# Second pair's spreads, squares and layer 1 ahead of most of the first pair's layer 2, one lookup bank's fold moved between engines, and parts of the tail moved into TensorE's waits

## The chip, the cores and the metric

The kernel runs on the 8 cores of one Trainium2 chip. Each core takes 128 of the 1024 samples and runs the same program on them; no core waits for another. The metric is the device time of the slowest core in microseconds (us), lower is better. TensorE, VectorE, ScalarE and GpSimd are the engines; profile rows call them PE, DVE, ACT and POOL, and SP is the engine that issues transfers. A name ending in q is an engine's own sequencer.

## What is computed

A compressed interaction network of three layers on 24 embedded features of width 16, then a three-layer perceptron. Cut to what matters:

```python
e = stack([tbl_f[ids[:, f]] for f in range(24)], axis=1)      # [1024, 24, 16]
X0 = Xk = e
for W in (W0, W1, W2):                                         # 64 outputs each
    Wr = W.reshape(24, H_prev, 64)
    Xk = einsum('bfd,bhd,fho->bod', X0, Xk, Wr)
    outs.append(Xk.sum(axis=2))
z = concatenate(outs, axis=1)                                  # [1024, 192]
h = concatenate([z, dense_ctx], axis=1)
h = maximum(h @ W_top1 + b_top1, 0)
h = maximum(h @ W_top2 + b_top2, 0)
y = h @ W_top3
```

## The kernel before

It is written engine by engine: each of the blocks for sync, gpsimd, tensor, vector and scalar is one stream in the order written, and counting semaphores join them. An instruction that waits holds up everything behind it on its engine.

**Embedding.** Eleven tables are gathered by GpSimd's indirect transfers. The thirteen small ones lie in SBUF and are looked up in four banks: TensorE picks a group of rows by a one-hot matmul (line 625), VectorE masks them (`keep_rows`, 849 to 857), and the masked rows are summed by VectorE's reduction (`add_rows`, 859: banks 0 and 3) or by GpSimd's folds (`fold_rows`, `last_fold`, 405 to 419: banks 1 and 2). The sums count up `rows_found` and `rows_summed`.

**Split and fills.** `split` (754) cuts each half of the features into three bf16 parts, TensorE transposes them (`transpose_parts`, 499), and ScalarE (first half) or VectorE (second half) copies them into `x0_parts`, in four pieces k of 32 samples by 16 dimensions. Pieces 0 and 1 are the first pair, 2 and 3 the second. A fill (510) is two matmuls, one for each half of a PSUM bank, that spreads some features over the partitions: "by_f" fills are copied into `x0_by_f` by ScalarE, "left" fills are copied by ScalarE too, and "right" fills are multiplied by their left factor by VectorE (`square`, 780). `BANK_OF` (276) gives each fill's bank, and a fill waits until the fill before it in its bank has been used. While TensorE waits for the second half's parts it runs `keep_warm` matmuls on zeros (609).

**Layers.** `layer1` (522) multiplies the squares with the weights into x1; `copy_x1` takes it to SBUF; `spread_x1` (533) spreads x1 over the partitions for j = 0 and 1; VectorE multiplies the spread with four or five quads of features (`product`, 796) out of PSUM, GpSimd the one or two others from ScalarE's copy (`copy_spread`, 982). `layer2` (555) contracts each quad's product. All this is done for the first pair and then for the second; the second pair's fills are mixed in between the first pair's layer-2 quads. ScalarE's block lists its copies in one fixed order (1048 to 1107), and fills are counted as copied in that order.

**Tail.** x2 is copied by ScalarE and transposed by groups of samples (575), `interact` (584) multiplies it with block-diagonal features that GpSimd makes (`block_diagonal`, 441), from `embedded_df`, which goes through DRAM and back; `sum_z1` and `sum_z3` sum over the dimension and the features; the top layers follow (731 to 750).

## Time and profile before

| what | us |
|---|---|
| three runs shown: median, lowest, highest | 89.24, 88.88, 89.8 |
| the profiled execution's own time | 88.99 |
| its span on the slowest core, from first to last instruction | 87.2 |
| spans of the eight cores | 84.5 to 87.2 |
| TensorE busy in the span | 69.1 |
| VectorE, GpSimd, ScalarE busy | 51.3, 39.7, 36.3 |

The profiled execution is one of the program's, seen on its slowest core, core 1. Timeline rows give start, duration, engine and line, the operation with what it writes and reads, and in brackets how long the engine stood idle before it and what ended that. Matmuls are pipelined: a row's duration holds the last one's way through the array, so the next may start before it ends.

### The profile page before, as it was taken

To read this page: it belongs to the slowest core of one execution; us is meant where nothing else is said; L and a number is where in the kernel's file an instruction comes from. 1 tells how busy PE (TensorE), PEld (TensorE's weight loads), DVE (VectorE), ACT (ScalarE), POOL (GpSimd) and SP (SyncE) were. 2 spreads that over 40 slices of the span, in tenths; PEclk is the share of its full clock that TensorE was granted. 3 is DMA by queue.
4 is the path that set the end of the run, shared out by engine and by line. 5 is a ranking of instruction groups with operands and counts; after the bars stand their busy time and mean duration, and the time that the engine had idled before them with its cause. 6 is when DMAs were issued, how large, how long until landed. Compare 5 with 4: busy or idle time off the path is not lost.

```text
span 87.2 us, 1415 instructions; the slowest of 8 cores (84.5 to 87.2 us)
## 1 busy us (share of the span) xinstructions
PE 69.1 (79%) x492; PEld 34.7 (40%) x492; DVE 51.3 (59%) x108; ACT 36.3 (42%) x91; POOL 39.7 (45%) x45
## 2 busy tenths in 40 slices
PE   0006149977797999699879999977999999899981
PEld 0001049934135442233222323211333644599970
DVE  5789915959485754199677759009999700141220
ACT  0420663207900945398625134569930300540411
POOL 1377887835840191074599400008999950000000
PEclk9999999999659999999999999999999999999999
DMA  0444430405023521124910000000000000000000
GB/s 9 82 81 113 108 93 8 100 4 180 11 90 39 83 49 32 43 72 65 313 17 8 0 0 0 0 0 0 0 0 8 0 0 4 0 0 8 0 0 0
DMA packets 7891, 3.53 MB, mean 41 GB/s; under 512 B 4514, under 2 KB 7548, under 8 KB 7884
## 3 DMA queue, kind: packets, MB, share of 16 engines
q1 hardware_dynamic: 6750, 2.87, 13.6%
q10 hardware_dynamic: 782, 0.48, 2.2%
q0 software_dynamic: 352, 0.09, 1.6%
q8 instruction: 4, 0.07, 0.3%
q14 instruction: 3, 0.02, 0.1%
HBM read 3.24 MB, written 0.20 MB: 39 GB/s over the span
## 4 chain that ended last, share of the span: by engine, by line
PE 65%; ACT 11%; DVE 8%; issue 8%; DMA 5%; SPq 0%; DVEq 0%; ACTq 0%
PE x_ps L570 18%; PE x_ps L527 7%; PE x_ps L518 5%; PE spread_ps L542 5%; PE x_ps L625 5%; DMA ident<-in_identity 5%; ACT x_by_f L962 4%; DVE squares L793 4%; PE x_ps L612 4%; PE x_ps L604 3%; PE spread_ps L518 2%; ACT x_parts L962 2%; ACT x_spread_sb L962 2%; PE spread_ps L618 2%; PE x_ps L506 2%
## 5 line engine op out<-in xcount | busy, mean ns | idle before, releaser
L816 DVE TENSOR_TENSOR products<-x_by_f,spread_ps 128x1024 f32<-128x1024 f32 x17 | 19.8, 1216 | 5.1 <-issue 4.3
L570 PE MATMUL x_ps<-products,w_sb 128*64 128x512 f32 x72 | 17.7, 596 | 0.0
L466 POOL TENSOR_TENSOR pool_products<-x_by_f,x_spread_sb 128x1024 f32<-128x1024 f32 x5 | 11.8, 2368 | 12.3 <-ACT x_spread_sb L962 10.0
L518 PE MATMUL x_ps<-x_parts,selects 128*64 128x512 bf16 x64 | 11.2, 386 | 2.2 <-ACT x_by_f L962 1.3
L393 POOL DMA_INDIRECT embedded<-in_tbl,ids_sb x11 | 10.6, 963 | 5.2 <-issue 2.7
L962 ACT ACTIVATE x_by_f<-x_ps 128x512 f32<-128x512 f32 x18 | 9.8, 600 | 4.0 <-PE x_ps L518 4.0
L518 PEld LDWEIGHTS x_ps<-x_parts,selects 128*64 128x64 bf16 x64 | 3.6, 108 | 13.8 <-issue 4.9
L444 POOL TENSOR_TENSOR block_x<-grouped_x,mask 128x1536 f32<-128x1536 f32 x2 | 5.7, 2841 | 5.3 <-DMA grouped_x<-x_groups 5.3
L618 PE MATMUL spread_ps<-products,ones 128*128 128x512 bf16 (+1 forms) x4 | 1.9, 529 | 7.2 <-DVE products L888 6.9
L570 PEld LDWEIGHTS x_ps<-products,w_sb 128*64 128x64 f32 x72 | 5.2, 136 | 5.5 <-issue 3.4
L527 PE MATMUL x_ps<-squares,w_sb 96*64 96x512 f32 (+2 forms) x24 | 7.3, 596 | 0.0
L962 ACT ACTIVATE x_spread_sb<-spread_ps 128x512 f32<-128x512 f32 (+2 forms) x7 | 5.5, 782 | 3.5 <-PE spread_ps L542 2.1
L625 PE MATMUL x_ps<-products 125*128 125x128 f32 (+1 forms) x20 | 4.4, 407 | 2.9 <-issue 2.9
L518 PE MATMUL spread_ps<-x_parts,selects 128*64 128x512 bf16 x24 | 4.7, 408 | 1.9 <-ACT x_by_f L962 0.6
L570 PE MATMUL x_ps<-pool_products,w_sb 128*64 128x512 f32 x24 | 6.0, 592 | 0.0
L625 PEld LDWEIGHTS x_ps<-products 125*128 125x128 f32 x20 | 4.2, 303 | 3.5 <-issue 3.5
L542 PE MATMUL spread_ps<-x_sb,select 64*128 64x512 f32 x16 | 4.6, 637 | 0.7 <-issue 0.7
L962 ACT ACTIVATE x_by_f<-spread_ps 128x512 f32<-128x512 f32 x6 | 3.1, 593 | 4.3 <-PE spread_ps L518 4.3
L854 DVE TENSOR_TENSOR products<-x_ps,low_mask 128x128 f32<-128x128 f32 (+4 forms) x6 | 2.0, 390 | 3.9 <-issue 2.9
L962 ACT ACTIVATE inter<-x_ps 128x512 f32<-128x512 f32 (+3 forms) x5 | 2.6, 515 | 4.0 <-PE x_ps L518 4.0
L962 ACT ACTIVATE x<-x_ps 128x256 f32<-128x256 f32 x4 | 2.1, 625 | 5.0 <-PE x_ps L570 5.0
L944 DVE COPY grouped_x<-spread_ps 128x256 f32<-128x256 f32 x1 | 0.4, 425 | 6.4 <-PE spread_ps L579 6.4
(125 smaller groups left out, 111.3 us busy)
## 6 DMA issues: line engine op xcount, KB each, us to landing
top_sb<-in_top SPq DMA_DIRECT2D x1, 512.0 KB, 4.5
products<-in_tbl ACTq DMA_DIRECT2D x6, 78.1 KB
products<-in_tbl SPq DMA_DIRECT2D x7, 62.5 KB
w_sb<-in_w SPq DMA_DIRECT2D x1, 384.0 KB, 3.5
top_z<-in_top SPq DMA_DIRECT2D x1, 256.0 KB, 3.9
w_sb<-in_w SPq DMA_DIRECT2D x7, 32.0 KB, 2.2
x_groups<-embedded_df SPq DMA_DIRECT2D x1, 192.0 KB, 1.9
grouped_x<-x_groups SPq DMA_DIRECT2D x1, 192.0 KB, 3.6
```

Source lines behind the costliest of these rows:

```text
L393: nc.gpsimd.indirect_dma_start(out=embedded[:, PLACES.index(f), :], out_offset=None, in_=tables[f], in_offset=bass.IndirectOffsetOnAxis(ap ...
L444: nc.gpsimd.tensor_tensor(block_x0[:, g, 1:, :], grouped_x0[:, g, :].unsqueeze(3).broadcast_to(shape), mask[:].unsqueeze(1).unsqueeze(1).b ...
L466: nc.gpsimd.tensor_tensor(both(pool_products[:, n % POOL_RING]), pair_columns(x0_by_f[:, i, :], c), both(x1_spread_sb[:, spread % 2]), ALU ...
L518: mm = nc.tensor.matmul(fill_bank(n)[columns], selects[:, SELECTS.index((kind, which)), columns], x0_parts[:, k * BANK:(k + 1) * BANK], st ...
L527: mm = nc.tensor.matmul(x1_ps[u * HIDDEN:(u + 1) * HIDDEN, bank, :], w0_sb[0:rows, group, :], squares[0:rows, group, k * BANK:(k + 1) * BANK],
L542: nc.tensor.matmul(spread_ps[:, j, u, :], select[own, j, :], x1_sb[own, c, :], start=True, stop=True).then_inc(x1_spread, 1)
L570: mm = nc.tensor.matmul(x2_ps[u * HIDDEN:(u + 1) * HIDDEN, c, :], w1_sb[:, j, i, :], of_i[:, u, :], start=(j == 0 and i == order[0]), stop ...
L612: nc.tensor.matmul(bank, warm[:, 0:P], warm[:, P:], start=True, stop=True)
L618: nc.tensor.matmul(high_banks[:, columns], ones[:], spread_ids[:, columns], start=True, stop=True).then_inc(ids_spread, 1)
L625: mm = nc.tensor.matmul(lookup_banks[bank][:, n * rows * DIM:(n + 1) * rows * DIM], one_hot[0:HIGH, at * P:(at + 1) * P], tables_sb[at], s ...
L816: nc.vector.tensor_tensor(both(products[:, n % RING]), x0, both(spread_ps[:, j]), ALU.mult).then_inc(products_made, 1)
L962: return nc.scalar.activation(dst, src, ACT.Copy)
```

## The change

Five things change places; no arithmetic is added but that one sum is done by another engine's operation.

- Lookup bank 2 is summed by VectorE's `add_rows(2)`, right behind bank 3, where GpSimd folded it in three steps.
- ScalarE copies `embedded` to `embedded_df`, where GpSimd did. GpSimd's mask columns and first block-diagonal product move behind its products for the first pair.
- One warming matmul fewer (7 for 8); the fourth early fill takes another bank and stands behind the wait for the masked lookups. `BANK_OF` is a written-out list.
- TensorE issues all twelve of the first pair's layer-1 fills ahead of its layer 1, waits less often for layer 2 in between, and has the second pair's layer 1 and first spread ahead of more of the first pair's layer 2; VectorE's squares and ScalarE's copies follow that order.
- In the tail, all interactions of piece 1 go into the middle of the last layer-2 block, and three of the four z1 products of the first top layer go ahead of the last transposes, in banks that are free by then.

```diff
-WARM_PARTS, WARM_SPLIT = 6, 8
+WARM_PARTS, WARM_SPLIT = 6, 7
-        z3_banks = [x1_ps[:, 1], x2_ps[:, 0]]
-        mlp1_banks = [spread_ps[:, 0, 0], spread_ps[:, 0, 1], x1_ps[:, 0], spread_ps[:, 1, 0]]
+        z3_banks = [spread_ps[:, 0, 0], spread_ps[:, 0, 1]]
+        mlp1_banks = [x1_ps[:, 1], x1_ps[:, 0], x2_ps[:, 0], spread_ps[:, 1, 0]]
-        BANK_OF = ([1, 2, 3, 1] + [n % 6 for n in range(len(FIRST_FILLS))] + ...
+        BANK_OF = (1, 2, 3, 0) + (0, 1, 2, 3, 4, 5, 6, 0, 1, 2, 4, 3) + (6, 5, 6, 4, 7, 4, 6, 7) + (4, 6) + (7, 6) * 9
 # gpsimd
-            pool.wait_ge(masked_made, kept_until(2))
-            fold_rows(2, 3, slice(0, 4), slice(4, 8))
-            fold_rows(2, 4, slice(0, 2), slice(2, 4))
-            last_fold(2, 5, 0, 1)
...
-            nc.gpsimd.tensor_copy(embedded_df[:], embedded[:].rearrange("p f d -> p d f")).then_inc(x0_permuted, 1)
...
-            block_diagonal(0)
             products_of(0, 0)
             products_of(0, 1)
+            mask_columns()
+            block_diagonal(0)
             reduce_z1(0)
 # tensor
-            for of in EARLY_FILLS:
+            for of in EARLY_FILLS[0:3]:
                 fill(*of)
             pe.wait_ge(masked_made, kept_until(3))
+            fill(*EARLY_FILLS[3])
             keep_warm(WARM_SPLIT, x1_ps[:, 1])
             transpose_parts(1, 0)
             transpose_parts(1, 1)
-            for k in (0, 1):
+            for of in FIRST_FILLS[0:5]:
+                fill(*of)
+            for k in (2, 3):
                 pe.wait_ge(parts_copied[k], 2)
-            for of in FIRST_FILLS[0:8]:
+            for of in FIRST_FILLS[5:12]:
                 fill(*of)
...
+            fill(*MIDDLE_FILLS[3])
+            pe.wait_ge(x1_copied, 1)
             pe.wait_ge(select_ready, 1)
             spread_x1(0, 0)
-            for of in MIDDLE_FILLS[2:4]:
-                fill(*of)
+            fill(*MIDDLE_FILLS[4])
             spread_x1(0, 1)
...
-            layer2(0, 0, 1, 2)
-            for of in MIDDLE_FILLS[6:8]:
-                fill(*of)
-            layer2(0, 0, 2, 3)
-            for of in LAST_FILLS[0:2]:
-                fill(*of)
-            layer2(0, 0, 3, 4)
-            for of in LAST_FILLS[2:4]:
-                fill(*of)
-            layer2(0, 0, 4, 5)
+            fill(*MIDDLE_FILLS[7])
+            layer2(0, 0, 1, 3)
+            for of in LAST_FILLS[0:4]:
+                fill(*of)
+            layer2(0, 0, 3, 5)
...
-            for of in LAST_FILLS[14:16]:
-                fill(*of)
-            layer2(0, 1, 4, 5)
-            spread_x1(1, 0)
-            for of in LAST_FILLS[16:20]:
-                fill(*of)
-            layer2(0, 1, 5)
+            layer2(0, 1, 3, 4)
+            spread_x1(1, 0)
+            for of in LAST_FILLS[14:16]:
+                fill(*of)
+            layer2(0, 1, 4, 5)
+            for of in LAST_FILLS[16:18]:
+                fill(*of)
+            layer2(0, 1, 5)
+            for of in LAST_FILLS[18:20]:
+                fill(*of)
             spread_x1(1, 1)
...
-            layer2(1, 1)
-
-            interact(1, range(CHUNK_G // 2))
+            layer2(1, 1, 0, 3)
+            interact(1, range(CHUNK_G))
+            layer2(1, 1, 3)
+            pe.wait_ge(z1_copied, 1)
...
+            for m in range(M1 - 1):
+                top1_of_z1(m)
             transpose_groups(1, 0)
             transpose_groups(1, 1)
-            interact(1, range(CHUNK_G // 2, CHUNK_G))
 # vector
+            add_rows(2)
             split(1)
...
-            square(0, 2)
-            square(0, 3)
+            for group in (0, 1):
+                square(group, 2)
+                square(group, 3)
             product(0, 1, 0)
-            square(1, 2)
-            square(1, 3)
-            product(0, 1, 1)
             square(2, 2)
             square(2, 3)
-            product(0, 1, 2)
-            product(0, 1, 3)
+            for i in range(1, dve_quads(0, 1)):
+                product(0, 1, i)
 # scalar
+            copy(embedded_df[:], embedded[:].rearrange("p f d -> p d f")).then_inc(x0_permuted, 1)
...
+            copy_by_f(2, 0)
             copy_x1(0)
+            copy_by_f(2, 1)
+            copy_by_f(3, 0)
             copy_spread(0, 0)
-            for i in (2, 3):
-                for k in (0, 1):
-                    copy_by_f(i, k)
+            copy_by_f(3, 1)
             copy_spread(0, 1)
```

**TensorE from the first pair's second spread on.** An `x_ps<-x_parts,selects` row is fills (two matmuls each), a `products,w_sb` or `pool_products,w_sb` row a quad of layer 2, `squares,w_sb` layer 1, `spread_ps<-x_sb,select` a spread. Before:

```order
L542 MATMUL spread_ps<-x_sb,select 128x512 x2
L518 MATMUL x_ps<-x_parts,selects 64x512 x2
L570 MATMUL x_ps<-products,w_sb 64x512 x2
L518 MATMUL x_ps<-x_parts,selects 64x512 x2
L570 MATMUL x_ps<-products,w_sb 64x512 x2
L518 MATMUL x_ps<-x_parts,selects 64x512 x4
L570 MATMUL x_ps<-products,w_sb 64x512 x2
L518 MATMUL x_ps<-x_parts,selects 64x512 x4
L570 MATMUL x_ps<-pool_products,w_sb 64x512 x2
```

And in the changed kernel:

```order
L534 MATMUL spread_ps<-x_sb,select 128x512 x2
L510 MATMUL x_ps<-x_parts,selects 64x512 x4
L562 MATMUL x_ps<-products,w_sb 64x512 x2
L510 MATMUL x_ps<-x_parts,selects 64x512 x2
L562 MATMUL x_ps<-products,w_sb 64x512 x4
L510 MATMUL x_ps<-x_parts,selects 64x512 x8
L562 MATMUL x_ps<-pool_products,w_sb 64x512 x2
L562 MATMUL x_ps<-products,w_sb 64x512 x2
L510 MATMUL x_ps<-x_parts,selects 64x512 x4
```

Two quads stand in a row and four fills of the second pair behind them, where a quad stood behind every one or two fills.

**TensorE around the second pair's first spread.** Before:

```order
L518 MATMUL x_ps<-x_parts,selects 64x512 x4
L570 MATMUL x_ps<-products,w_sb 64x512 x2
L542 MATMUL spread_ps<-x_sb,select 128x512 x2
L518 MATMUL x_ps<-x_parts,selects 64x512 x8
L570 MATMUL x_ps<-products,w_sb 64x512 x2
L542 MATMUL spread_ps<-x_sb,select 128x512 x2
L570 MATMUL x_ps<-products,w_sb 64x512 x4
```

And in the changed kernel:

```order
L562 MATMUL x_ps<-products,w_sb 64x512 x2
L534 MATMUL spread_ps<-x_sb,select 128x512 x2
L510 MATMUL x_ps<-x_parts,selects 64x512 x4
L562 MATMUL x_ps<-products,w_sb 64x512 x2
L510 MATMUL x_ps<-x_parts,selects 64x512 x4
L562 MATMUL x_ps<-products,w_sb 64x512 x2
L510 MATMUL x_ps<-x_parts,selects 64x512 x4
L534 MATMUL spread_ps<-x_sb,select 128x512 x2
L562 MATMUL x_ps<-products,w_sb 64x512 x4
```

The spread is one quad and two fills earlier, and the first pair's last two quads stand between the last six fills.

**ScalarE around the first pair's spreads.** `x_sb` is the copy of x1, the two `x_spread_sb` rows of 512 the halves of the first spread, the row of 1024 the second spread. Before:

```order
L962 ACTIVATE x_by_f<-x_ps 128x512 x2
L962 ACTIVATE x_sb<-x_ps 128x512
L962 ACTIVATE x_spread_sb<-spread_ps 128x512 x2
L962 ACTIVATE x_by_f<-x_ps 128x512 x4
L962 ACTIVATE x_spread_sb<-spread_ps 128x1024
```

And in the changed kernel:

```order
L956 ACTIVATE x_by_f<-x_ps 128x512 x3
L956 ACTIVATE x_sb<-x_ps 128x512
L956 ACTIVATE x_by_f<-x_ps 128x512 x2
L956 ACTIVATE x_spread_sb<-spread_ps 128x512 x2
L956 ACTIVATE x_by_f<-x_ps 128x512
L956 ACTIVATE x_spread_sb<-spread_ps 128x1024
```

Two fills are copied between x1 and the first spread, and only one between the two spreads.

## Rows read from the trace of the kernel before

**Rows 1.** The page's first line.

```profile
span 87.2 us, 1415 instructions; the slowest of 8 cores (84.5 to 87.2 us)
```

**Rows 2.** Span and granted clock of the cores, median of die 0.

```profile
die 0 (median of its cores): 86.8 us, clock 0.980
```

**Rows 3.** Windows of core 1: length, PE, PEld, DVE, ACT, POOL busy, clock, DMA.

```profile
25.00:26.00 1.00, 1.00 (x4) 0.35 (x3) 0.90 (x3) 0.00 (x0) 0.00 (x0) 0.52 0.52 187
...
35.00:62.00 27.00, 24.17 (x128) 7.76 (x128) 17.68 (x19) 15.65 (x28) 11.83 (x10) 1.00 0.16 42
```

**Rows 4.** TensorE's timeline, 22 to 36 us.

```profile
22.65 0.64 PE L518 MATMUL spread_ps<-x_parts,selects 128*64 128x512 bf16 x2 [0.56 <-ACT x_by_f L962]
23.22 3.24 PE L612 MATMUL x_ps<-warm 128*128 128x512 bf16 x8
26.39 1.00 PE L506 MATMUL x_ps<-ident_bf,parts 64*36 64x64 bf16 x32
27.93 1.05 PE L518 MATMUL spread_ps<-x_parts,selects 128*64 128x512 bf16 x8 [0.54 <-DVE x_parts L776]
...
35.59 1.22 PE L542 MATMUL spread_ps<-x_sb,select 64*128 64x512 f32 x4 [0.73 <-issue]
```

**Rows 5.** VectorE's timeline.

```profile
16.04 0.33 DVE L764 CAST parts<-embedded 128x192 bf16<-128x192 f32 x1
...
21.56 0.97 DVE L864 TENSOR_REDUCE embedded<-products 128x48 f32<-128x480 f32 x1
23.84 0.94 DVE L764 CAST parts<-embedded 128x192 bf16<-128x192 f32 x1 [1.30 <-POOL embedded L418]
...
25.61 0.36 DVE L770 TENSOR_TENSOR parts<-rest,parts 128x192 bf16<-128x192 f32 x1
27.07 1.45 DVE L776 COPY x_parts<-x_ps 36x512 bf16<-36x512 bf16 x4 [1.09 <-PE x_ps L506]
29.08 1.28 DVE L793 TENSOR_TENSOR squares<-x_by_f,spread_ps 96x512 f32<-96x512 f32 x2 [0.56 <-PE spread_ps L518]
...
58.96 10.27 DVE L816 TENSOR_TENSOR products<-x_by_f,spread_ps 128x1024 f32<-128x1024 f32 x9 [4.31 <-issue]
```

**Rows 6.** ScalarE's timeline.

```profile
20.09 2.03 ACT L962 ACTIVATE x_parts<-x_ps 36x512 bf16<-36x512 bf16 x4 [3.16 <-PE x_ps L506]
...
28.38 1.08 ACT L962 ACTIVATE x_by_f<-spread_ps 128x512 f32<-128x512 f32 x2 [4.34 <-PE spread_ps L518]
...
34.89 0.60 ACT L962 ACTIVATE x_sb<-x_ps 128x512 f32<-128x512 f32 x1 [0.29 <-PE x_ps L527]
```

**Rows 7.** GpSimd's timeline.

```profile
22.04 0.28 POOL L418 TENSOR_TENSOR embedded<-products 128x48 f32<-128x48 f32 x1
...
23.77 0.82 POOL L434 COPY embedded_df<-embedded 128x384 f32<-128x384 f32 x1
```

**Rows 8.** The chain of waits in order of time: start, us, what.

```profile
52.42 0.86 PE x_ps L570 x4
53.28 0.43 PE x_ps L518 x4
...
54.57 0.86 PE x_ps L527 x4
...
81.24 0.22 PE x_ps L732 x2
```

**Rows 9.** TensorE's fills of 36 to 62 us as one group, then its timeline.

```profile
L518 PE MATMUL x_ps<-x_parts,selects 128*64 128x512 bf16 x52 | 9.0, 387 | 2.2 <-ACT x_by_f L962 1.3 <-DVE squares L793 0.9
...
59.42 0.90 PE L518 MATMUL x_ps<-x_parts,selects 128*64 128x512 bf16 x4 [1.08 <-ACT x_by_f L962]
...
62.16 1.94 PE L570 MATMUL x_ps<-products,w_sb 128*64 128x512 f32 x8
...
75.12 0.88 PE L579 MATMUL spread_ps<-ident,x 128*128 128x128 f32 x4 [0.41 <-ACT x L962]
...
77.69 2.90 PE L604 MATMUL x_ps<-inter,w_sb 128*64 128x64 f32 x47
```

More of the change, by code:

```diff
@@ L612, in keep_warm, with top1_of_z1 @@
                     nc.tensor.matmul(bank, warm[:, 0:P], warm[:, P:], start=True, stop=True)
+            def top1_of_z1(m):
+                nc.tensor.matmul(mlp1_banks[m][:, 0:SAMPLES], top1_z1_dense[:, m * P:(m + 1) * P], z1_dense[:],
+                                 start=True, stop=False)
             pe.wait_ge(warm_cleared, 1)
@@ L646, in _ @@
             layer1(0, 1)
-            for of in FIRST_FILLS[8:12]:
+            for of in MIDDLE_FILLS[0:2]:
                 fill(*of)
@@ L685, in _ @@
             layer1(0, 3)
+            layer2(0, 1, 0, 1)
             for of in LAST_FILLS[8:10]:
[L687 to L689 removed]
                 fill(*of)
@@ L692, in _ @@
             layer1(1, 3)
-            layer2(0, 1, 2, 3)
+            for of in LAST_FILLS[10:12]:
+                fill(*of)
+            layer2(0, 1, 1, 3)
+            layer1(2, 2)
+            layer1(2, 3)
             for of in LAST_FILLS[12:14]:
@@ L727, in _ @@
             sum_z3(0)
-            pe.wait_ge(z1_copied, 1)
             sum_z3(1)
-            for m in range(M1):
-                nc.tensor.matmul(mlp1_banks[m][:, 0:SAMPLES], top1_z1_dense[:, m * P:(m + 1) * P], z1_dense[:],
-                                 start=True, stop=False)
+            top1_of_z1(M1 - 1)
             for c in range(PAIRS):
@@ L760, in split @@
                 wait_gathered(dve, half)
-                dve.wait_ge(rows_found, half + 1)
+                dve.wait_ge(rows_found, 3 if half else 1)
                 if half:
-                    dve.wait_ge(rows_summed, 2)
+                    dve.wait_ge(rows_summed, 1)
                 nc.vector.tensor_copy(own[0], whole).then_inc(rest_step, 1)
@@ L1051, in _ @@
                 copy_by_f(0, k)
+            for half in range(HALVES):
+                wait_gathered(act, half)
+            act.wait_ge(rows_found, 3)
+            act.wait_ge(rows_summed, 1)
+            copy(embedded_df[:], embedded[:].rearrange("p f d -> p d f")).then_inc(x0_permuted, 1)
             for k in (0, 1):
@@ L1074, in _ @@
             copy_x1(1)
-            for k in (2, 3):
-                copy_by_f(2, k)
+            copy_by_f(2, 2)
+            copy_by_f(2, 3)
             copy_spread(1, 0)
```

33 lines of the change are left out of this document (11 added, 22 removed).

## Prediction

> **What bounds the kernel now.** I read the page first, then the spans of the cores, TensorE's timeline on the slowest core, the chain of waits, and the other engines' timelines where TensorE waits. The profiled execution took 88.99 us with a span of 87.2 us on core 1 [rows 1], so 1.8 us lie around the span; the median of the three runs shown is 89.24 us, 0.25 above this execution. I count on core 1 and take the differences from 88.99.
>
> Two stretches are to be seen. Up to 26.39 us the kernel is a latency chain: tables, lookups, split, transposes, with TensorE warming or waiting. I call 26.39, the start of the second half's transposes [rows 4], the mark. From there on TensorE carries the time: from 35 to 62 us it is busy 24.17 of 27 us at full granted clock [rows 3], its fills wait 2.2 us in all [rows 9], and there is little else on the chain than its units: 0.86 for a quad of layer 2 or a pair of layer-1 matmuls, 0.43 for two fills [rows 8]. So the change can win in two ways only: an earlier mark, or fewer waits after it.
>
> **The front, to the mark.** Three things stand ahead of the mark: VectorE's split, the fourth early fill, and the warming matmuls.
>
> The split. VectorE ends its reduction of lookup bank 3 at 22.53 (21.56 + 0.97), but starts the cast at 23.84, when GpSimd's second fold releases it (the first, of bank 1, ended at 22.32) [rows 5, 7]. The change gives bank 2 to VectorE as a second reduction, of 384 elements. No row has it: bounded by the 480-element row it costs between 0.78 (in proportion) and 0.97; I take 0.85, as most of the row's time goes with the elements. With 0.14 for issue and semaphores the cast then starts near 23.5, a gain of only 0.3. More comes from the cast itself: in the second half it took 0.94, and GpSimd's copy to `embedded_df` (23.77, 0.82) ran in the same stretch; in the first half the same cast took 0.33 [rows 5, 7]. That copy goes to ScalarE, so I take 0.33. The rest of the split (24.78 to 25.97) stays 1.19: parts at about 25.05 in place of 25.97.
>
> The Trainium skill, "VectorE: DVE Perf Modes", section "Rules for kernel authors", speaks against this part: it calls tensor_reduce VectorE's slowest operation, never faster than one element a cycle, and advises to restructure it off a hot path. By its 0.96 GHz the new reduction would be 0.40 us, an estimate from that page, and the parts 0.45 earlier still; the row at 2.0 ns an element is twice as slow as that, so the measurement decides.
>
> The fill. The fourth early fill waited 0.56 for ScalarE's copy out of its bank and started at 22.65 [rows 4]. It now takes another bank and needs the fourth piece of parts, copied at 22.12 (20.09 + 2.03) [rows 6], and the lookups masked, which they are by 21.56 [rows 5]: it starts at 22.17, 0.48 earlier.
>
 With one less (0.4) and the fill 0.48 earlier, the mark is 0.9 earlier, 25.5, if the clock falls as before. If it does not fall, warming ends before 24, and the parts set the mark at 25.05 + 0.05: 1.3 earlier. So this term is 0.9 to 1.3; I take 0.9, as the fall is in the median core of die 0 (clock 0.980) [rows 2].
>
> ScalarE's new copy costs nothing: at worst the 0.82 it took on GpSimd [rows 7], and ScalarE is idle for 4.34 us from 24.04 [rows 6]. GpSimd's mask and first block-diagonal product move behind its first three products; they are needed only for the interactions near 68.
>
> **From the mark to the first spread.** Before: first fill at mark + 1.54, spread at mark + 9.20 (35.59) [rows 4]. Now the first fill waits for one piece copied, not two; the four copies take 1.45, a pitch of 0.34 [rows 5], so it starts at mark + 1.2. Twelve fills at 0.215, of which one waits 0.2 for the first square (0.68, pitch 0.60) [rows 5], are issued by 3.95; three layer-1 pairs and three fills follow without a wait, since the six squares then run ahead of them: 3 x 0.86 + 3 x 0.215, and 0.17 for the last matmul's way through the array (0.387 a matmul against 0.215 from one to the next) [rows 8, 9], make x1 at 7.35. The fourth middle fill and the copy of x1 (0.60) [rows 6] bring the spread to 8.07. Gain 1.1.
>
> **From there to the second pair's layer 2.** Here most of that 1.1 is given back. VectorE's first half-product starts 1.23 after the spread, at 9.3. Its second half waits for ScalarE's copy of that half, and ScalarE must now first copy a fill that TensorE issues behind the spread (issued 9.2, ended 9.6, copied 10.25), so it comes at 10.85, 0.8 late. With 0.6 for it and 1.14 for each of the other four products the fifth ends near 16.05. TensorE, early, waits for products one, two and three: 0.5, 0.5, 0.3. Then it issues four fills of the second pair; they alternate between two banks, so the fourth waits for the first square, which now stands behind all five products: square done at 16.65, a wait of 1.35. Layer 1 runs on with waits of 0.4 and 0.4 for two more squares, and the second pair's spread must wait 0.8 for the copy of x1, with no work put into that wait: it starts near mark + 29.3. ScalarE then copies two fills ahead of the spread, so VectorE's nine products (10.27) start at mark + 33.0, where they started at 32.57 (58.96) [rows 5]; they still stay ahead of TensorE, which needs the last of them near mark + 45.4 and gets it at 43.3. The 1.08 wait at 59.42 [rows 9] shrinks to 0.3 + 0.3. Adding the units, the second pair's layer 2 starts at mark + 35.4; before, it was 35.77 (62.16) [rows 9]. Gain 0.4. Its ends: 1.1 if nothing is given back, and a loss of 0.6 if each of the ten waits named here is 0.1 longer than I have it.
>
> **The tail.** Three of the four z1 products of the top layer (0.22 each, 0.67) [rows 8] go into TensorE's wait for ScalarE's x2 copy, of which 0.41 was idle before [rows 9]. But piece 1's interactions leave it: ten groups took from 76.00 (75.12 + 0.88) to 77.69 [rows 9], 0.17 each, so its four groups are 0.7, of which one half stood in that wait and the other behind the transposes, where it covered the copy of the groups. Now all four are on the path ahead of the wait, and the copy of the groups is waited for bare, about 0.15; the next interactions start 0.7 + 0.15 - 0.35 = 0.5 later, while the z1 products save 0.62 (0.67 less 0.05 of waiting for z3). Net gain 0.1, between -0.3 and +0.5.
>
> **Sum.** 0.9 + 0.4 + 0.1 = 1.4: 88.99 - 1.4 = 87.6 us.
>
> **Rivals.**
> The change doesn't do what it says: the reordering of layer 1 before layer 2 gains nothing and the waits take the tail's 0.1 too. For it: TensorE was nearly full already [rows 3], and the new order takes the layer-2 cover away ahead of the fills. Against: the units add up to 0.4 with those waits in. Only the front is left, and if the waits take half of that too, the time is 88.1 to 88.7.
>
> A larger gain: the clock falls on no core and VectorE's products start without the 0.8. Front 1.3, middle 1.1, tail 0.3: 86.3 us. Against it: the fall on die 0 [rows 2], and ScalarE's order, which is fixed.
>
> Slower: VectorE becomes the bound of the second pair's layer 1. The place is the fourth fill, which waits for a square behind five products (5 x 1.14, from 10.27 for nine [rows 5]); TensorE cannot go around it, and second-pair layer 1, x1, spread and products all move with it one for one. I have 1.35 of wait there. From 2.3 us more, two products' time, the gain of 1.4 and 1% are gone; with three products' time, 3.4, it is 91.0 us. For it: ScalarE's copies and the spread copies now interleave, and each late copy delays a product. Against: by then the inputs of products three to five are long copied.
>
> **How the numbers follow.** A measurement tells about 1% from no change: below 88.35 is faster, above 90.13 slower. Forecast 0.54, no gain in the middle 0.24, larger gain 0.09, slower 0.13. The forecast's cases lie from 87.0 to 88.3 and are faster, with the larger gain 0.61 after a share of 0.02 is taken for its upper edge; the second rival's are the same, with a share of the slower one's that stops short: 0.27; slower 0.12. The range, 86.4 to 89.2, takes in both ends of the front's and the tail's bounds and the second rival.
>
> **What would show it.** Right: the second cast at 0.33 and the second transposes 0.9 to 1.3 earlier on the slowest core; first spread 8.1 after them; one wait of over 1 us at the second pair's fourth fill, for a square; the second pair's layer 2 about 35.4 after the mark; the rest of the span near 60.3 from the mark (60.8 before). Wrong: the cast still near 0.9, a mark as late as before, or layer 2 of the second pair at 35.8 or more after the mark. A clock that falls after the mark, not ahead of it, would break the sum.

## The result, and the profile after

The changed kernel takes 88.34 us in the median of 22 runs (87.62 to 88.61), the kernel before 89.51 in the median of 22 (88.74 to 95.44); the ratio is 0.9894 with an interval of 0.9856 to 0.9933. The ratio leaves out executions in which one die ran slower than the other, so it is not the quotient of the medians. By it the change gains 1.1%, 0.95 us, small but clear of 1.0; forecast was 1.4 us and 87.6 us. The profiled execution of the changed kernel took 88.0 us, 0.99 less than that of before.

First the page's head and the spans of the cores, of the changed kernel:

```profile
span 86.0 us, 1410 instructions; the slowest of 8 cores (82.9 to 86.0 us)
...
core 0: 86.0 us, clock 0.980
core 1: 85.5 us, clock 1.000
```

The span of the slowest core is 1.2 us shorter than in [rows 1]. It is core 0 now, the only one whose clock fell; I read core 1, as before, whose clock did not fall. Of its 27 us from 35 to 62 TensorE is busy 24.52, against 24.17 [rows 3]: a little denser, no more.

TensorE's timeline on core 1 of the changed kernel (start, duration, and in brackets the idle time and what ended it):

```profile
22.54 0.41 PE L510 MATMUL spread_ps<-x_parts,selects 128*64 128x512 bf16 x2 [0.17 <-ACT x_parts L956]
22.88 1.68 PE L604 MATMUL x_ps<-warm 128*128 128x512 bf16 x7
24.88 1.00 PE L498 MATMUL x_ps<-ident_bf,parts 64*36 64x64 bf16 x32 [0.31 <-DVE parts L765]
26.13 1.05 PE L510 MATMUL spread_ps<-x_parts,selects 128*64 128x512 bf16 x8 [0.24 <-DVE x_parts L771]
...
33.21 1.22 PE L534 MATMUL spread_ps<-x_sb,select 64*128 64x512 f32 x4 [0.71 <-ACT x_sb L956]
...
41.79 0.41 PE L510 MATMUL x_ps<-x_parts,selects 128*64 128x512 bf16 x2 [1.13 <-DVE squares L788]
...
54.40 1.13 PE L534 MATMUL spread_ps<-x_sb,select 64*128 64x512 f32 x4 [0.69 <-ACT x_sb L956]
...
57.29 1.02 PE L562 MATMUL x_ps<-products,w_sb 128*64 128x512 f32 x4
58.45 0.90 PE L510 MATMUL x_ps<-x_parts,selects 128*64 128x512 bf16 x4
59.28 1.13 PE L534 MATMUL spread_ps<-x_sb,select 64*128 64x512 f32 x4
60.34 1.94 PE L562 MATMUL x_ps<-products,w_sb 128*64 128x512 f32 x8
...
74.02 0.87 PE L571 MATMUL spread_ps<-ident,x 128*128 128x128 f32 x4
75.07 0.27 PE L584 MATMUL spread_ps<-block_x,grouped_x 128*64 128x104 f32 x1 [0.18 <-DVE grouped_x L939]
...
76.44 2.96 PE L596 MATMUL spread_ps<-inter,w_sb 128*64 128x64 f32 x48
79.33 0.49 PE L608 MATMUL spread_ps<-z_dense,top_z_dense 80*128 80x128 f32 x2
79.80 0.91 PE L732 MATMUL x_ps<-z,top_z 128*128 128x128 f32 x6
```

The mark is at 24.88, 1.5 us ahead of [rows 4], and on the slowest core (0) at 25.20, 1.2 ahead. Counted from the mark, the first spread is at 8.33 (9.20 before), the wait of over 1 us forecast for the second pair's fourth fill stands at 16.91 (the row at 41.79), the second pair's layer 2 starts at 35.46 (35.77 in [rows 9]), and the rest of the span is 60.66 us (60.81 before). So only 0.15 of the gain lies behind the mark, and the mean over all eight cores of the mark is 23.9, 1.2 less than the 25.1 of before. How steady this ruler is shows from core to core: in either kernel the time from mark to end agrees within 0.1 us on all cores whose clock stood at full level there.

VectorE on the same core:

```profile
21.52 1.68 DVE L859 TENSOR_REDUCE embedded<-products 128x48 f32<-128x480 f32 x2
23.29 0.33 DVE L759 CAST parts<-embedded 128x192 bf16<-128x192 f32 x1
...
24.47 0.36 DVE L765 TENSOR_TENSOR parts<-rest,parts 128x192 bf16<-128x192 f32 x1
...
35.93 0.69 DVE L804 TENSOR_TENSOR products<-x_by_f,spread_ps 128x512 f32<-128x512 f32 x1 [0.80 <-ACT x_spread_sb L956]
...
58.00 10.27 DVE L811 TENSOR_TENSOR products<-x_by_f,spread_ps 128x1024 f32<-128x1024 f32 x9 [3.93 <-issue]
```

The cast takes 0.33 where it took 0.94 [rows 5], and the second reduction, 0.80 by itself, adds 0.71 to the 0.97 of the first. The idle 0.80 at 35.93 is the late copy of the spread's second half, as forecast. The nine products start 33.12 after the mark, forecast at 33.0.

### The profile page after: what moved, and what is told of

It is laid out like the page before. It is cut to its first block, busy times and chain, and to the rows that moved or that the text cites. A ratio compares the mean times of both kernels' runs of the same rounds, so it can differ in the third digit from the quotient of the medians.

```text
span 86.0 us, 1410 instructions; the slowest of 8 cores (82.9 to 86.0 us)
## 1 busy us (share of the span) xinstructions
PE 69.1 (80%) x490; PEld 35.1 (41%) x491; DVE 49.9 (58%) x109; ACT 36.0 (42%) x92; POOL 37.5 (44%) x41
## 4 chain that ended last, share of the span: by engine, by line
PE 61%; ACT 12%; DMA 9%; issue 7%; DVE 7%; SPq 2%; DVEq 0%; ACTq 0%
PE x_ps L562 17%; DMA products<-in_tbl 9%; PE x_ps L622 5%; PE x_ps L510 5%; PE x_ps L519 5%; ACT x_by_f L956 4%; PE spread_ps L534 4%; PE x_ps L604 3%; PE spread_ps L596 3%; DVE products L811 3%; PE spread_ps L510 3%; DVE squares L788 2%; ACT x_parts L956 2%; PE x_ps L498 2%; ACT x_spread_sb L956 2%
## 5 line engine op out<-in xcount | busy, mean ns | idle before, releaser
L562 PE MATMUL x_ps<-products,w_sb 128*64 128x512 f32 x72 | 18.6, 599 | 0.1
L448 POOL TENSOR_TENSOR pool_products<-x_by_f,x_spread_sb 128x512 f32<-128x512 f32 x1 | 1.3, 1289 | 15.4 <-ACT x_spread_sb L956 15.4
L519 PE MATMUL x_ps<-squares,w_sb 96*64 96x512 f32 (+2 forms) x24 | 6.2, 592 | 0.0
L956 ACT ACTIVATE x_parts<-x_ps 36x512 bf16<-36x512 bf16 x4 | 2.0, 583 | 7.0 <-PE x_ps L498 7.0
L956 ACT ACTIVATE x_spread_sb<-spread_ps 128x1024 f32<-128x1024 f32 (+2 forms) x6 | 4.9, 830 | 0.0
L510 PE MATMUL spread_ps<-x_parts,selects 128*64 128x512 bf16 x24 | 4.0, 388 | 1.0 <-ACT x_parts L956 0.7
```

The lines of the kernel that those rows point to most:

```text
L510: mm = nc.tensor.matmul(fill_bank(n)[columns], selects[:, SELECTS.index((kind, which)), columns], x0_parts[:, k * BANK:(k + 1) * BANK], st ...
L519: mm = nc.tensor.matmul(x1_ps[u * HIDDEN:(u + 1) * HIDDEN, bank, :], w0_sb[0:rows, group, :], squares[0:rows, group, k * BANK:(k + 1) * BANK],
L562: mm = nc.tensor.matmul(x2_ps[u * HIDDEN:(u + 1) * HIDDEN, c, :], w1_sb[:, j, i, :], of_i[:, u, :], start=(j == 0 and i == order[0]), stop ...
L956: return nc.scalar.activation(dst, src, ACT.Copy)
```

## The experiments

The theory after the result: the front carries the whole gain; the middle gave 0.31 from the mark to the second pair's layer 2; the new tail takes 0.16 of that back, a loss where I forecast a gain of 0.1. Rivals were that the tail is as forecast and the loss is upstream, and that the middle is bound by VectorE and not by waits of the order. Below, "rest" is the time from the mark to the end of the span on core 1.

**The old tail in the changed kernel (k1).**

```diff
-            layer2(1, 1, 0, 3)
-            interact(1, range(CHUNK_G))
-            layer2(1, 1, 3)
-            for m in range(M1 - 1):
-                top1_of_z1(m)
+            layer2(1, 1)
+            interact(1, range(CHUNK_G // 2))
             transpose_groups(1, 0)
             transpose_groups(1, 1)
+            interact(1, range(CHUNK_G // 2, CHUNK_G))
...
-            top1_of_z1(M1 - 1)
+            for m in range(M1):
+                top1_of_z1(m)
```

The old banks of z3 and of the first top layer, and the old order of VectorE's copies there, come with it.

> The changed kernel with the tail of before (interactions of piece 1 in two halves, all four z1 products behind the sums of z3, the old banks). Theory: the new tail is a loss of 0.16 us, because the groups taken out of the wait for the x2 copy and out of the cover of the groups' copy cost more than the z1 products give back; so the time from the second half's transposes to the end is 60.50 us here (60.66 in the changed kernel, core 1), and from the second pair's layer 2 to the end it is 25.04 us as in before (25.20 in the changed kernel). Rival: the tail is as good as forecast and the second half of the kernel lost its 0.16 elsewhere (the waits upstream); then the stretch from layer 2 to the end grows here to about 25.3 us and the rest to 60.76 us.

Measured: rest 60.53, layer 2 of the second pair at 35.50, so 25.03 us from there to the end, as in before (25.04) and 0.17 less than in the changed kernel: the theory. The time is 87.94 us against 89.46, ratio 0.9861 (0.9792 to 0.9929). The new tail is a loss, and nothing upstream is needed for it.

**A tail with both covers (k8).** Two z1 products and half of the interactions in the wait for the x2 copy, the other half behind the transposes.

```diff
-            layer2(1, 1, 0, 3)
-            interact(1, range(CHUNK_G))
-            layer2(1, 1, 3)
+            layer2(1, 1)
...
-            for m in range(M1 - 1):
+            for m in (0, 2):
                 top1_of_z1(m)
+            interact(1, range(CHUNK_G // 2))
             transpose_groups(1, 0)
             transpose_groups(1, 1)
+            interact(1, range(CHUNK_G // 2, CHUNK_G))
...
-            top1_of_z1(M1 - 1)
+            for m in (1, 3):
+                top1_of_z1(m)
```

> The changed kernel with a tail in which both covers stand: the last layer-2 block runs whole, then two of the z1 products and half of piece 1's interactions stand in the wait for the x2 copy, the other half behind the last transposes as in before, and the other two z1 products behind the sums of z3. Theory: what the new tail lost is the cover; the sums of z3 start as early as in before (15.47 us after layer 2 of the second pair in place of 16.1) and two of the four z1 products (0.45 us) are off the end, so from layer 2 to the end it is 24.6 us (25.20 changed, 25.04 before) and the rest is 60.05 us. Rival: the tail is bound by the copies of ScalarE and VectorE, and the order on TensorE changes nothing: 25.0 to 25.2 us.

Measured: rest 60.28, from layer 2 to the end 24.80. TensorE, core 1, of this kernel:

```profile
57.78 1.94 PE L562 MATMUL x_ps<-products,w_sb 128*64 128x512 f32 x8
...
71.05 0.66 PE L571 MATMUL spread_ps<-ident,x 128*128 128x128 f32 x4
71.64 0.30 PE L584 MATMUL x_ps<-block_x,grouped_x 128*64 128x104 f32 x1
...
73.47 2.96 PE L596 MATMUL spread_ps<-inter,w_sb 128*64 128x64 f32 x48
76.36 0.49 PE L608 MATMUL x_ps<-z_dense,top_z_dense 80*128 80x128 f32 x2
76.69 0.39 PE L608 MATMUL spread_ps<-z_dense,top_z_dense 80*128 80x128 f32 x2
76.91 0.83 PE L732 MATMUL x_ps<-z,top_z 128*128 128x128 f32 x6
```

The sums of z3 start 15.69 after layer 2 (16.10 in the changed kernel, 15.5 before), 0.2 later than I expected, since two products and half of the groups are a little more than the wait holds: no idle time is left ahead of the transposes. From the first sum of z3 to the next top-layer products (76.91) it is nearly as long with two z1 products behind the sums as with one: 3.44 here, 3.36 in the changed kernel. So of the three products that the change moves ahead, the third is worth 0.08: behind the sums it would stand in a wait for the copies of z3 that is there anyway. The time is 87.83 us against 89.46, ratio 0.9855 (0.9765 to 0.9944).

**The front alone (k2).** The kernel before with the front's edits only:

```diff
-WARM_PARTS, WARM_SPLIT = 6, 8
+WARM_PARTS, WARM_SPLIT = 6, 7
...
+            add_rows(2)
...
+            copy(embedded_df[:], embedded[:].rearrange("p f d -> p d f")).then_inc(x0_permuted, 1)
```

> The kernel before with only the front of the change: bank 2 summed by VectorE, the copy to embedded_df by ScalarE, seven warming matmuls, the fourth early fill in another bank and behind the masks. Theory: the front carries nearly all of the gain, so the second half's transposes start as early as in the changed kernel (mean over the cores 23.9 us against 25.2 in before) and the rest of the span stays as in before, 60.7 to 60.8 us; the time is 0.986 to 0.990 of before. Rival: the reordering behind the transposes carries half of it; then the time here is 0.994 to 0.996 of before. A third possibility is that GpSimd's mask and block-diagonal product, moved behind its products, need the new order: then the rest is over 61 us.

Measured: rest 60.74 to 60.81 on every core, as before, and 88.38 us against 89.46: ratio 0.9878 (0.9792 to 0.9965). The mean mark is 24.5, not 23.9. The mark moves by some tenths from one execution to the next; over this kernel and k1, k7 and k8, all with this front, the means are 23.5 to 24.5, all below the 25.1 of before. GpSimd's mask columns and block-diagonal product keep their old place in this edit, so the third possibility is not put to the test. The front alone gives what the whole change gives, within the interval.

The spans of all executions on record say the same: the slowest core's span is 87.59 us on the mean of 31 executions of before (one of 95.2 us left out), 86.40 in the four of k2 and 86.25 in the 22 of the changed kernel. They show besides that the time gains 0.2 less than the span: around the slowest core's span lie 1.75 to 1.85 us in before, but 1.94 to 1.99 in k2 and 1.92 to 2.37 in the changed kernel. So this loss comes with the front; what makes it stays open.

**Bank 2 back to GpSimd (k5), and the copy to `embedded_df` back to GpSimd (k6).**

```diff
 # k5, GpSimd in place of VectorE
+            fold_rows(2, 3, slice(0, 4), slice(4, 8))
+            fold_rows(2, 4, slice(0, 2), slice(2, 4))
+            last_fold(2, 5, 0, 1)
...
-            add_rows(2)
...
 # k6, GpSimd in place of ScalarE
+            nc.gpsimd.tensor_copy(embedded_df[:], embedded[:].rearrange("p f d -> p d f")).then_inc(x0_permuted, 1)
...
-            copy(embedded_df[:], embedded[:].rearrange("p f d -> p d f")).then_inc(x0_permuted, 1)
```

> The changed kernel with lookup bank 2 folded by GpSimd as in before; the copy to embedded_df stays on ScalarE. Theory: VectorE's reduction of bank 2 gains some tenths only against the folds, and the larger part of the front is the short cast. So on the cores whose lookups come last, from the start of bank 3's reduction to the cast it is 2.27 us as in before (1.77 in the changed kernel), and the cast is 0.33 us long, as no GpSimd copy runs beside it. Rival: the cast is long whatever runs beside it when GpSimd has just written the rows it reads: 0.9 us.

> The changed kernel with the copy to embedded_df back on GpSimd, released by the same sums as the cast. Theory: GpSimd's copy is what stretches VectorE's cast, so the cast is 0.94 us here (0.33 in the changed kernel), with the GpSimd copy (0.8 us) in the same stretch, and from the start of bank 3's reduction to the last of the parts it is 0.6 us more than in the changed kernel (3.3 us on its cores 1 and 3). Rival: the 0.94 us came from the data that GpSimd's folds had just written; then the cast is 0.33 us here and the parts are not later.

Measured in k5: the cast is 0.32 to 0.33 us on every core, and 2.27 to 2.29 us behind the start of bank 3's reduction on cores 1, 5 and 7: the theory. So VectorE's reduction of bank 2 is worth 0.50, where I forecast 0.3.

Measured in k6, VectorE and then GpSimd on core 1:

```profile
21.66 0.32 DVE L764 CAST parts<-embedded 128x192 bf16<-128x192 f32 x1
22.02 0.95 DVE L766 TENSOR_TENSOR rest<-embedded,parts 128x192 f32<-128x192 f32 x1
```

```profile
21.81 0.88 POOL L429 COPY embedded_df<-embedded 128x384 f32<-128x384 f32 x1 [1.14 <-DVE embedded L864]
```

Neither expectation holds as written: the cast is short, but it is the instruction behind it, the subtraction, that takes 0.95 (0.48 in the changed kernel), and the parts come 3.75 after the start of bank 3's reduction in place of 3.30. Here the cast had started first and GpSimd's copy second; in before the copy started first (23.77) and the cast (23.84) took 0.94 [rows 5, 7].
**No separate wait for the copy of x1 (k7).**

```diff
-            pe.wait_ge(x1_copied, 1)
             pe.wait_ge(select_ready, 1)
             spread_x1(0, 0)
```

> The changed kernel without the separate wait for the copy of x1 that it sets ahead of the first spread (the spread's own first matmul still waits for the same count). Theory: the separate wait holds back the weight load of the spread, so the spread starts 0.24 us after the copy ends in the changed kernel and 0.10 us here, as in before; the first spread comes 0.14 us earlier, and the rest of the span is 60.52 us in place of 60.66. Rival: the 0.24 us are the way of the semaphore and stay as they are: spread still 0.24 us after the copy, rest 60.66 us. In a second rival the spread is earlier but the 0.14 us are given back at the fourth fill of the second pair, whose square stands behind VectorE's products, which ScalarE's copies set.

ScalarE's copy and TensorE's spread in this kernel, core 1:

```profile
29.98 0.60 ACT L955 ACTIVATE x_sb<-x_ps 128x512 f32<-128x512 f32 x1 [0.30 <-PE x_ps L519]
```

```profile
30.68 1.22 PE L534 MATMUL spread_ps<-x_sb,select 64*128 64x512 f32 x4 [0.55 <-issue]
```

The copy ends at 30.58 and the spread starts 0.10 later; in the changed kernel it ends at 32.97 and the spread starts at 33.21. The spread's weight load moves with it: it starts 0.07 behind the copy here (30.65), 0.21 in the changed kernel (33.18). Layer 2 of the second pair comes at 35.31 in place of 35.46, and the rest is 60.53: 0.13 earlier down to the end, as the theory says. By the times alone (88.5 against 89.46 us, ratio 0.9907, 0.9845 to 0.9968) nothing so small is to be seen.

**ScalarE's order at the first spread (k4), and fills in the wait of the second (k3).**

```diff
 # k4, ScalarE
             copy_by_f(2, 1)
-            copy_by_f(3, 0)
             copy_spread(0, 0)
+            copy_by_f(3, 0)
 # k3, TensorE
             layer2(0, 1, 3, 4)
-            spread_x1(1, 0)
             for of in LAST_FILLS[14:16]:
                 fill(*of)
+            spread_x1(1, 0)
             layer2(0, 1, 4, 5)
```

> The changed kernel with ScalarE's copy of the first spread ahead of its copy of the fill that TensorE issues behind that spread (the change has them the other way round). Theory: this order is what puts VectorE's first pair late and makes the wait of 1.13 us at the second pair's fourth fill; here the second half of VectorE's first product starts 0.8 us earlier (10.25 us after the start of the second half's transposes, 11.05 in the changed kernel), the square that the fourth fill waits for as well, the wait shrinks to 0.3 to 0.5 us, and the second pair's layer 2 starts near 34.7 us (35.46). Rival: the copy of the fill, now late, holds back VectorE's third or fourth product by as much, so the wait stays above 1 us and layer 2 stays at 35.4 to 35.5.

> The changed kernel with two fills of the second pair moved ahead of that pair's first spread, into TensorE's wait of 0.69 us for the copy of x1, in which nothing is put. Theory: the middle term came out at 0.31 us and not more because of waits with no work in them; TensorE is the bound of this stretch, so the two fills (0.43) cost nothing there and what stood behind the spread comes 0.4 us earlier: the spread itself stays at 29.5 us after the start of the second half's transposes, VectorE's nine products may start earlier than 33.12 (two fills are copied sooner, 31.9 to 32.7), the second pair's layer 2 starts at 35.0 in place of 35.46, and the rest of the span is 60.2 in place of 60.66. Rival: ScalarE and VectorE are the bound of the second pair's products, and TensorE's idle time there costs nothing: layer 2 comes earlier, but the wait for the products grows by as much, and the rest stays 60.6.

Measured in k4: VectorE's second half-product starts 0.80 earlier, layer 2 of the second pair at 34.73, rest 59.95. That is the theory, but one number of it is wrong: the wait at the fourth fill does not shrink.

```profile
33.89 0.69 DVE L804 TENSOR_TENSOR products<-x_by_f,spread_ps 128x512 f32<-128x512 f32 x1
```

```profile
39.82 0.41 PE L510 MATMUL x_ps<-x_parts,selects 128*64 128x512 bf16 x2 [1.13 <-DVE squares L788]
```

It is 1.13 as in the changed kernel, and comes 0.73 earlier with all that is around it (16.18 after the mark, 16.91 before the edit). In the changed kernel TensorE's quads ahead of it are held up by the same products: two fills, three quads and a fill between them go from 35.76 to 39.84, 4.08 us, where in k4 the same work, from 34.55 to 37.87, takes 3.32 without a stop. So TensorE comes to the wait 0.73 earlier, as the square does, and both ends move together. VectorE's products of the first pair are the chain there, and the wait is only where TensorE shows it.

Measured in k3: rest 59.66, twice the gain that I expected.

```profile
53.63 1.13 PE L534 MATMUL spread_ps<-x_sb,select 64*128 64x512 f32 x4 [0.17 <-ACT x_sb L956]
...
57.50 1.13 PE L534 MATMUL spread_ps<-x_sb,select 64*128 64x512 f32 x4
58.56 1.94 PE L562 MATMUL x_ps<-products,w_sb 128*64 128x512 f32 x8
```

The spread stays at 29.52; from it to the next one it is 3.87 us, in the changed kernel 4.88 (54.40 to 59.28). Of that 1.01, 0.43 are the fills themselves, and 0.52 are waits of the fills behind them: those at 58.45 in the rows of the changed kernel start 0.3 after the quad ahead of them is issued (57.29 and 0.86, the unit of [rows 8]), and the spread follows them after 0.83, where it follows the same fills after 0.61 in k3. With the first two fills copied early, those waits are gone. The time is 87.13 us against 89.61.

**Warming matmuls (k14 with four, k18 with eight).** The edit is `WARM_SPLIT` 4 or 8 in place of 7.

> The changed kernel with four warming matmuls ahead of the second half's transposes in place of seven. Theory: on cores whose clock falls there, the warming matmuls and not the parts set the start of the transposes (0.4 us each), and on cores whose parts come early they set it at 0.22 us each; with three fewer the transposes start 0.05 to 0.4 us behind the parts on every core, and the mean over the cores of the gap between parts and transposes falls from 0.5 to 0.6 us to under 0.25. Rival: with less warming TensorE stands idle ahead of the transposes, the clock is low on more cores when the transposes and the first fills run, and what is won ahead is lost behind: first spread later than 8.34 us after the start of the transposes on several cores (8.5 on one core in the changed kernel).

> The changed kernel with eight warming matmuls as in before. Theory: one warming matmul is worth 0.4 us on the cores where the clock has fallen and at most 0.22 us on the others, nothing where the parts come last; so the start of the transposes moves by that on the first kind of core (gap between parts and transposes 1.4 to 1.9 us there), the slowest core is 0 to 0.4 us later, and the time is 0 to 0.4% above the changed kernel's, at the edge of what the comparison can tell. Rival: one matmul fewer costs as much as it gives, since the clock falls later; then the gap behind the parts is the same as with seven.

Windows of k14's core 1 (length, busy time of PE, PEld, DVE, ACT, POOL, then the granted clock), and its TensorE:

```profile
23.00:24.00 1.00, 1.00 (x6) 0.31 (x4) 0.91 (x2) 1.00 (x4) 0.00 (x0) 1.00 0.00 0
24.00:25.00 1.00, 0.10 (x1) 0.00 (x0) 0.90 (x4) 1.00 (x3) 0.00 (x0) 1.00 0.00 0
...
26.00:27.00 1.00, 0.76 (x17) 0.59 (x15) 0.96 (x3) 0.00 (x0) 0.00 (x0) 0.92 0.61 201
27.00:28.00 1.00, 1.00 (x8) 0.55 (x6) 0.68 (x3) 0.64 (x2) 0.00 (x0) 0.50 0.02 3
```

```profile
25.36 1.00 PE L498 MATMUL x_ps<-ident_bf,parts 64*36 64x64 bf16 x32 [1.26 <-DVE parts L765]
26.61 1.74 PE L510 MATMUL spread_ps<-x_parts,selects 128*64 128x512 bf16 x8 [0.24 <-DVE x_parts L771]
...
35.20 1.22 PE L534 MATMUL spread_ps<-x_sb,select 64*128 64x512 f32 x4 [0.68 <-ACT x_sb L956]
```

The theory's half came true, as the transposes start 0.05 to 0.06 behind the parts on every core. The rival's half decides on this core: TensorE stood idle 1.26 us ahead of them, the clock then went to the lower of its two levels, 1.2 GHz, while the fills ran, eight of their matmuls took 1.74 in place of 1.05, and the first spread came at 9.84 in place of 8.34. Idle time alone does not decide, though: core 3 of the same execution stood idle a little longer and kept the full clock (its fills took 1.05):

```profile
25.24 1.01 PE L498 MATMUL x_ps<-ident_bf,parts 64*36 64x64 bf16 x32 [1.28 <-DVE parts L765]
26.49 1.05 PE L510 MATMUL spread_ps<-x_parts,selects 128*64 128x512 bf16 x8 [0.24 <-DVE x_parts L771]
```

The clock fell on core 1 alone here, on two or three cores in the other three executions. All four times, 88.66 to 89.49 us, lie above the 22 of the changed kernel (87.62 to 88.61); the median is 89.38, with the kernel before at 89.30 beside it. Where the warming itself meets the lower clock, the price is paid in warming: core 0 of the changed kernel shows it, in its windows and then on TensorE.

```profile
23.00:24.00 1.00, 1.00 (x4) 0.38 (x3) 0.79 (x3) 1.00 (x3) 0.00 (x0) 0.50 0.02 8
24.00:25.00 1.00, 1.00 (x3) 0.15 (x1) 0.00 (x0) 0.32 (x1) 0.00 (x0) 0.50 0.00 0
```

```profile
20.36 1.27 PE L510 MATMUL spread_ps<-x_parts,selects 128*64 128x512 bf16 x6 [0.49 <-ACT x_parts L956]
21.80 0.41 PE L510 MATMUL spread_ps<-x_parts,selects 128*64 128x512 bf16 x2 [0.17 <-ACT x_parts L956]
...
25.20 1.19 PE L498 MATMUL x_ps<-ident_bf,parts 64*36 64x64 bf16 x32
```

There the last split operation ended at 23.86 and the transposes started at 25.20, behind the warming. With eight (k18), the gap behind the parts was 1.21 on the one core whose clock fell ahead of the transposes, no more than the 1.34 with seven; but that gap also hangs on when the parts come. From the first early fill to the mark it is 5.25 on that core, and 4.48 to 5.03 on the fifteen cores with a fallen clock in the kernels here that have seven and the early fill moved. So the eighth cost at least 0.2 there, on one core. The time is 88.46 us against 89.30, ratio 0.9824 (0.967 to 0.9979), which does not tell it from seven.

**The edits together (k9), and with four warming matmuls (k15).** k9 has the edits of k3, k4, k7 and k8; k15 has `WARM_SPLIT` 4 besides.

> The changed kernel with four of the edits above together: the two fills ahead of the second pair's spread (1.01 us less from the start of the second half's transposes to the end, alone), ScalarE's copy of the spread first (0.73), no separate wait for the copy of x1 (0.15), the tail in which both covers stand (0.40). Theory: each takes another wait away and they add up, 2.3 us: from 60.66 to 58.4 us for the rest of the span on an undisturbed core, the nine products of the second pair start near 31.0 and that pair's layer 2 near 33.6 after the start of the second half's transposes; the time is 0.962 to 0.968 of before. Rival: two of them shorten the same chain (VectorE's products of the first pair, then the spread, then the products of the second), VectorE becomes the bound, and one of the two gains is lost: the rest is 59.1 to 59.4 us.

> The four edits together, and four warming matmuls in place of seven. Theory: the two parts are independent, so the rest of the span is that of the four edits together (58.4 us) on cores whose clock stays up, and the transposes start earlier by 0 to 1.2 us, according to the core; time 0.1 to 0.8 us below that of the four edits alone. Rival: the clock falls in the transposes on the slowest cores, the rest grows to 58.6 to 59 us there, and the time is the same as that of the four edits alone.

Measured in k9: rest 58.31 to 58.44 on all cores, layer 2 of the second pair at 33.57, the nine products at 30.93. The four gains add up. The time is 85.98 us (85.4 to 86.32, 8 runs) against 89.3 (88.66 to 89.78, 11 runs), ratio 0.9586 (0.9353 to 0.982), into which two executions of each enter; by the medians it is 3.3 us, and 2.4 us below the changed kernel's median, with all eight times below the lowest of the changed kernel (87.62). In k15 the rest is 58.3 on six cores, but 59.88 on cores 1 and 3, where the clock fell in the fills, and the time is 86.93: the rival, and more than it asked for. k9 is the best kernel of this study.

## Why the prediction was right or wrong

**The front: about right in size, in part by luck, and by other shares.** Forecast 0.9 to 1.3 earlier with 0.9 taken; on the slowest core it is 1.19, and the front alone (k2) makes 1.1 us of time. Of the 1.19, 0.46 are luck of the execution: core 0's first early fill started at 20.36, that of core 1 in before at 20.82, ahead of all that was changed.

```profile
20.82 1.27 PE L518 MATMUL spread_ps<-x_parts,selects 128*64 128x512 bf16 x6 [0.50 <-ACT x_parts L962]
```

On the path that the forecast added up, from that fill to the mark, it is 4.84 in place of 5.57: 0.73 and not 0.9, of which 0.39 for the fourth fill (idle 0.17 in place of 0.56), forecast at 0.48, and 0.34 for the warming, forecast at 0.4. And the clock did not fall "as before": the mean granted clock was under 0.99 on 38 of 176 cores in the 22 executions of the changed kernel, on 110 of 248 in the 31 of before.

The shares of the split were off too. VectorE's reduction of bank 2 was worth 0.50 (k5), not 0.3; it takes 0.80 by itself and added 0.71, below my lower bound of 0.78, since it starts before the one ahead of it has ended. By the Trainium skill, "VectorE: DVE Perf Modes", section "Rules for kernel authors", the estimate had been 0.40: the 0.80 of the trace is twice that, as the row of before had let expect. The short cast came out at 0.33 as forecast, for the reason given. On core 1 of the changed kernel the clock did not fall, and the parts and not the warming set the mark; in before its clock had fallen and the warming ended 0.42 behind the parts (25.97 to 26.39). So its gain of 1.5 is the case that the forecast put at 1.3.

**The middle: the mechanism right, the size 0.09 off.** Each named place was found: the late second half-product (11.05 after the mark, forecast 10.85), the wait of over 1 us at the fourth fill (1.13, forecast 1.35), the 0.69 ahead of the second pair's spread (0.8), the products at 33.12 (33.0), layer 2 at 35.46 (35.4). The gain is 0.31 where I forecast 0.4. The step that I left out is the separate wait ahead of the first spread, which came at 8.33 and not 8.07: it adds 0.15 (k7), and without it layer 2 is at 35.31, a gain of 0.46.

**The tail: wrong, in sign.** The step that failed is that the next interactions start 0.5 later, while the z1 products save 0.62, for a net gain of 0.1. Measured, the sums of z3 start 0.62 later and what follows them is 0.46 shorter: a loss of 0.16, confirmed by putting the old tail back (k1). Two terms of that sum were mis-sized. The copy of the groups, no longer covered, lengthens the way from the transposes to the next interactions by 0.24 (from 74.02 to 75.07, 1.05, in the rows of the changed kernel; from 75.12 to 75.93, 0.81, in before), not 0.15. And of the three z1 products the third saves 0.08 and not 0.22, since the wait for the copies of z3, which I priced at 0.05, is 0.25 with one product left to cover it (79.33 to 79.80 less 0.22). k8 shows that a part of the idea was good: with both covers kept, the tail gains 0.24 over that of before. TensorE's first interaction behind the last transposes (75.12) in before:

```profile
75.93 0.30 PE L592 MATMUL x_ps<-block_x,grouped_x 128*64 128x104 f32 x1
```

**The sum.** Slowest core against slowest core, the mark came 1.19 earlier and the rest was the same, since the fallen clock on core 0 takes 0.14 (60.80 there). A second step failed here: I put the 1.8 us around the span at no change, and it is 2.0 (k2 has it too). From the forecast 1.4 the front adds 0.29, the middle takes 0.09, the tail 0.26, core 0's clock 0.14 and the time around the span 0.2: 1.0, the 0.99 between the two profiled executions. The one from which I counted, 88.99, was 0.5 below the median of the 22 runs; so the time is 0.74 above the forecast, while the gain, 0.95 by the ratio, is 0.45 short of it. The rival "no gain in the middle" named 88.1 to 88.7, and the time lies there, but not for its reason: the middle gained 0.31, the tail took half of it back, and 0.2 went around the span. The slower rival had its place right (the fourth fill), but the wait was 1.13, less than the 1.35 of the sum, where that rival needs 2.3 more.

What stays open: what decides on which cores the clock falls in an execution, where the 0.2 us around the span come from, and what the eighth warming matmul costs beyond that one core.

## What to carry to other kernels

A piece of work taken out of a wait must be priced by what then stands bare on both sides, and a piece put ahead of a wait is worth only what the wait behind does not already cover: measure the wait with the piece gone, not the piece. When a reordering gains less than its units, look for the waits in which nothing stands and for copies listed ahead of the one that a chain waits for; two such moves here gave 1.0 (k3) and 0.7 us (k4) of the time behind the mark. And when TensorE's wait for an engine seems to be the loss, check whether the work ahead of the wait hangs on that engine too, since then the wait only moves.

## What the runs showed of the hardware

- A separate wait ahead of a matmul's own cost 0.14 us on TensorE: 0.24 from the end of the copy to the spread with it, 0.10 without it (k7).
- GpSimd's copy of 0.8 to 0.9 us made a VectorE cast of 0.33 take 0.94 when the copy started first (before), and left the cast at 0.32 but made the subtraction behind it 0.95 in place of 0.48 when the cast started first (k6).
- After 1.26 us without work on TensorE the granted clock was 0.50 during the fills, and the first spread came 1.5 us later (k14, core 1); on core 3 of the same execution it stayed at 1.00 after 1.28 us without work.
